# Pairing the small products of an attention edge stage differently on TensorE

### Which function is being tuned?

```python
def tensor_product(x_e, sh, w, C):
    acc = sh[:, 0:1] * (x_e @ C[:, 0, :])
    for s in range(1, S):                      # S = 9
        acc = acc + sh[:, s:s + 1] * (x_e @ C[:, s, :])
    return acc * w

def mlp2(x, w1, b1, w2, b2):
    return jax.nn.relu(x @ w1 + b1) @ w2 + b2
...
x_dst = tfn_features[edge_dst]
wk = mlp2(edge_features, k_w1, k_b1, k_w2, k_b2)
wv = mlp2(edge_features, v_w1, v_b1, v_w2, v_b2)
k = tensor_product(x_dst, edge_sh, wk, Cqk).reshape(-1, H, DQK)
v = tensor_product(x_dst, edge_sh, wv, Cv).reshape(-1, H, DV)
attn = jnp.einsum('ehd,ehd->eh', q[edge_src], k)
amax = jax.ops.segment_max(attn, edge_src, num_segments=n)
ex = jnp.exp(attn - amax[edge_src])
denom = jax.ops.segment_sum(ex, edge_src, num_segments=n)
alpha = ex / (denom[edge_src] + 1e-16)
upd = jax.ops.segment_sum(v * alpha[..., None], edge_src, num_segments=n)
```

### What does the change do?

The second product of the value weights is put right behind that of the key weights, in other rows and another bank (bO). The first edge product is made for two steps at once, in every second step: the features of one step lie in rows 0 to 63, those of the next in rows 64 to 127, and w1 is held twice; the second result goes to bS, which the head sum uses too. `ef` has two places for each half, and its load is issued two steps ahead. `wv` has two places. The running sums are turned after two further value products instead of before them, and the head sum follows directly behind. TensorE's loop goes over four steps instead of two.

```diff
--- before.py
+++ after.py
@@ -547,7 +547,7 @@
                 rst = sb(ctx, "rst", [P, 2, SC])
                 hid = sb(ctx, "hid", [P, 2, SC])
                 wk = sb(ctx, "wk", [P, SC])
-                wv = sb(ctx, "wv", [P, SC])
+                wv = sb(ctx, "wv", [P, 2, SC])
                 kw = sb(ctx, "kw", [P, SC])
                 qk = sb(ctx, "qk", [P, SC])
                 val = sb(ctx, "val", [P, 2, SC])
@@ -562,7 +562,8 @@
                 pairs += [(ck[D:P, j, :], a["Cqk"][2 * j + 1]) for j in range(ZPAIRS - 1)]
                 pairs += [(cv[0:D, j, :], a["Cv"][2 * j]) for j in range(ZPAIRS - 1)]
                 pairs += [(cv[D:P, j, :], a["Cv"][min(2 * j + 1, S9 - 1)]) for j in range(ZPAIRS)]
-                pairs += [(w1[D:P, 0:D], a["k_w1"]), (w1[D:P, D:2 * D], a["v_w1"]), (b1[0:D, :], a["k_b1"]),
+                pairs += [(w1[h * D:(h + 1) * D, k * D:(k + 1) * D], a[n]) for h in range(2) for k, n in enumerate(("k_w1", "v_w1"))]
+                pairs += [ (b1[0:D, :], a["k_b1"]),
                           (b1[D:P, :], a["v_b1"]), (w2[0:D, :], a["k_w2"]), (w2[D:P, :], a["v_w2"]),
                           (b2[:, 0:1], a["k_b2"]), (b2[:, 1:2], a["v_b2"]),
                           (headsum[:], a["headsum"])]
@@ -593,9 +594,6 @@
                                 sp.dma_start(idx[:, n, :], a["idx"][bass.ds(t + 2, 1)].rearrange("t p j -> p (t j)")).then_inc(idx_in[n].h, 16)
                             if known_lt(t, T):
                                 if known_ge(t, 2):
-                                    sp.wait_ge(h_ps.h, h_ps.at(t - 1))
-                                sp.dma_start(ef[D:P, par, :], a["ef"][:, bass.ds(t * SC, SC)]).then_inc(ef_in[par].h, 16)
-                                if known_ge(t, 2):
                                     sp.wait_ge(z_ok.h, z_ok.at(t - 1))
                                 sp.dma_start(sh[0:D, par, :, :], a["sh"][0:S9:2, bass.ds(t * SC, SC)].partition_broadcast(D)).then_inc(sh_in[par].h, 16)
                                 sp.dma_start(sh[D:P, par, 0:ZPAIRS - 1, :], a["sh"][1:S9:2, bass.ds(t * SC, SC)].partition_broadcast(D)).then_inc(sh_in[par].h, 16)
@@ -603,12 +601,18 @@
                                 if known_ge(t, 2):
                                     sp.wait_ge(arg_ok.h, arg_ok.at(t - 1))
                                 sp.dma_start(rst[:, par, :], edges(reset_add, t).partition_broadcast(P)).then_inc(rst_in[par].h, 16)
+                            if known_lt(t, T - 2):
+                                if known_ge(t, 2):
+                                    sp.wait_ge(h_ps.h, h_ps.at(t - 1))
+                                    nc.sync.sem_inc(S("sp_turn").h, 1)
+                                sp.dma_start(ef[D - D * par:P - D * par, (r + 3) // 2 % 2, :], a["ef"][:, bass.ds((t + 2) * SC, SC)]).then_inc(ef_in[par].h, 16)
                             if known_ge(t, 3):
                                 u = t - 3
                                 sp.wait_ge(o_ok.h, o_ok.at(u + 1))
                                 sp.dma_start(rows0[bass.ds(u * SC, SC), :].rearrange("(c p) w -> p c w", p=P),
                                              o[:, 1 - par, :, :]).then_inc(stored[1 - par].h, 16)
                         for t in range(2):
+                            sp.dma_start(ef[D - D * t:P - D * t, t, :], a["ef"][:, t * SC:(t + 1) * SC]).then_inc(ef_in[t].h, 16)
                             sp.dma_start(idx[:, t, :], a["idx"][t:t + 1].rearrange("t p j -> p (t j)")).then_inc(idx_in[t].h, 16)
                         run_ring(sp, body, T, after=3)
                         for j in range(2):
@@ -637,18 +641,31 @@
 
                     @block.tensor
                     def _(pe):
-                        def heads_in(t, par, i):
-
-                            pe.wait_ge(ef_in[par].h, ef_in[par].at((i + 1) * 16))
-                            if known_ge(t, 1):
-                                pe.wait_ge(hid_ok.h, hid_ok.at(t))
-                            nc.tensor.matmul(bH[:], w1[D:P, :], ef[D:P, par, :], start=True, stop=True).then_inc(h_ps.h, 1)
+                        def rows_in(t, par, i):
+
                             pe.wait_ge(x_got[par].h, x_got[par].at((i + 1) * (16 * CH)))
                             if known_ge(t, 1):
                                 pe.wait_ge(z_ok.h, z_ok.at(t))
                             for c in range(CH):
                                 mm = nc.tensor.transpose(bX[:, c * P:(c + 1) * P], gx[:, par, c, :], ident[:])
                             mm.then_inc(xT.h, 1)
+
+                        def hidden_in(t, par, i, slot):
+
+                            odd, even = slice(0, D), slice(D, P)
+                            if known_ge(t, 1):
+                                pe.wait_ge(ef_in[1].h, ef_in[1].at((i + 1) * 16))
+                                pe.wait_ge(hid_ok.h, hid_ok.at(t))
+                                if known_lt(t, T - 1):
+                                    pe.wait_ge(ef_in[0].h, ef_in[0].at((i + 2) * 16))
+                                    if known_ge(t, 2):
+                                        pe.wait_ge(arg_ok.h, arg_ok.at(t - 1))
+                                nc.tensor.matmul(bH[:], w1[odd, :], ef[odd, slot, :], start=True, stop=True).then_inc(h_ps.h, 1)
+                                if known_lt(t, T - 1):
+                                    nc.tensor.matmul(bS[:], w1[even, :], ef[even, slot, :], start=True, stop=True).then_inc(h_ps.h, 1)
+                            else:
+                                pe.wait_ge(ef_in[0].h, ef_in[0].at(16))
+                                nc.tensor.matmul(bH[:], w1[even, :], ef[even, slot, :], start=True, stop=True).then_inc(h_ps.h, 1)
 
                         def queries_in(t, par, i):
                             if known_ge(t, 1):
@@ -668,33 +685,37 @@
                                                       start=(j == first), stop=(j == last))
                             return mm
 
-                        def body(t, par, i):
+                        def body(t, r, k):
+                            par, i = r % 2, nth(r, k)
                             nxt = (t + 1, 1 - par, i + par)
                             mid = known_ge(t, 0) and known_lt(t, T)
                             if mid:
                                 pe.wait_ge(hid_ok.h, hid_ok.at(t + 1))
                                 if isinstance(t, int) and t == 1:
+                                    pe.wait_ge(wk_ok.h, wk_ok.at(1))
                                     pe.wait_ge(wv_ok.h, wv_ok.at(1))
                                 if known_ge(t, 2):
                                     pe.wait_ge(o_ok.h, o_ok.at(t - 1))
                                 nc.tensor.matmul(bW[:], w2[0:D, :], hid[0:D, par, :], start=True, stop=True).then_inc(wk_ps.h, 1)
+                                nc.tensor.matmul(bO[:], w2[D:P, :], hid[D:P, par, :], start=True, stop=True).then_inc(wv_ps.h, 1)
                             if known_lt(t, T - 1):
-                                heads_in(*nxt)
+                                rows_in(*nxt)
+                                if par == 0 or not known_ge(t, 0):
+                                    hidden_in(*nxt, (r + 2) // 2 % 2)
                             if mid:
-                                pe.wait_ge(wk_ok.h, wk_ok.at(t + 1))
-                                nc.tensor.matmul(bW[:], w2[D:P, :], hid[D:P, par, :], start=True, stop=True).then_inc(wv_ps.h, 1)
                                 pe.wait_ge(z_ok.h, z_ok.at(t + 1))
                                 if known_ge(t, 1):
                                     pe.wait_ge(kw_ok.h, kw_ok.at(t))
                                 contract(bK, ck, par, range(ZPAIRS)).then_inc(k_ps.h, 1)
                                 if known_ge(t, 1):
                                     pe.wait_ge(val_ok.h, val_ok.at(t))
-                                contract(bV, cv, par, (ZPAIRS - 1,))
+                                contract(bV, cv, par, (ZPAIRS - 1, 0, 1))
                             if known_ge(t, 1):
                                 pe.wait_ge(scanned.h, scanned.at(2 * t))
                                 if known_ge(t, 2):
                                     pe.wait_ge(o_ok.h, o_ok.at(t - 1))
                                 if mid:
+                                    pe.wait_ge(wk_ok.h, wk_ok.at(t + 1))
                                     pe.wait_ge(wv_ok.h, wv_ok.at(t + 1))
                                 for c in range(CH):
                                     nc.tensor.transpose(bO[:, c * P:(c + 1) * P], num[:, 1 - par, c * P:(c + 1) * P], ident[:])
@@ -703,15 +724,16 @@
                                 mm.then_inc(o_ps.h, 1)
                             if mid:
 
-                                contract(bV, cv, par, range(1))
                                 pe.wait_ge(qk_ok.h, qk_ok.at(t + 1))
                                 if known_ge(t, 1):
```

(25 more changed lines are left out.)

### What did one profiled run look like?

One profiled execution on the slowest core, in us unless ns is written; L12 is line 12 of the kernel. 1 busy time (PEld: TensorE's weight loads), 2 busy tenths in 40 slices (PEclk: granted clock), 3 DMA queues, 4 the chain that ended last, 5 costly groups with the idle time before them and its releaser, 6 DMA issues. The chain is left out here.

```text
span 6762.2 us, 113725 instructions
## 1 busy us (share of the span) xinstructions
PE 5475.7 (81%) x22651; PEld 3082.3 (46%) x22652; DVE 4569.2 (68%) x9744; ACT 1954.3 (29%) x5150; POOL 3160.1 (47%) x3241
## 2 busy tenths in 40 slices
PE   1999869999999999999994588888846647777775
PEld 0444334444444444444442466666523335555554
DVE  5999857887887887887884376677821136666664
ACT  0333212222222222222221000000010028777783
POOL 1000045555555555555551377777200027767770
PEclk9999979999999999999997577777878869999996
DMA  2333278888888888888881244444247723333330
GB/s 61 124 122 123 106 159 183 182 184 184 181 185 183 182 185 183 182 184 183 182 184 41 62 103 98 101 101 99 65 163 288 265 55 103 99 97 98 97 100 13
DMA packets 769772, 928.20 MB, mean 137 GB/s; under 512 B 220176, under 2 KB 514861, under 8 KB 769354
## 3 DMA queue, kind: packets, MB, share of 16 engines
q1 hardware_dynamic: 665764, 736.38, 41.6%
q0 software_dynamic: 103856, 190.18, 13.2%
HBM read 754.70 MB, written 171.39 MB: 137 GB/s over the span
## 5 line engine op out<-in xcount | busy, mean ns | idle before, releaser
L626 POOL DMA_INDIRECT gx<-tab_dup,idx x784 | 833.9, 1064 | 996.4 <-DMA idx<-in_idx 757.8
L1671 POOL DMA_INDIRECT gx<-tab_q,idx x784 | 745.0, 950 | 1017.0 <-DMA idx<-in_idx 723.4
L633 POOL DMA_INDIRECT gq<-tab_q,idx x784 | 740.5, 945 | 860.7 <-PE bank L658 680.5
L667 PE MATMUL bank<-z,cv 128*128 128x512 f32 (+1 forms) x1960 | 957.3, 602 | 0.0
L981 POOL DMA_INDIRECT gx<-tab,idx x784 | 749.7, 956 | 407.8 <-issue 228.0
L667 PE MATMUL bank<-z,ck 128*128 128x512 f32 (+1 forms) x1960 | 934.2, 614 | 0.0
L767 DVE TENSOR_TENSOR z<-bank,sh 128x2560 f32<-128x2560 f32 x196 | 553.7, 2825 | 195.6 <-PE bank L650 194.7
L1027 PE MATMUL bank<-msg,oh 128*96 128x260 f32 x1824 | 615.7, 497 | 45.1 <-DVE msg L1191 43.1
L667 PEld LDWEIGHTS bank<-z,ck 128*128 128x128 f32 (+1 forms) x1960 | 340.4, 189 | 580.9 <-issue 580.9
L1689 PE MATMUL bank<-vw,oe 128*128 (+1 forms) x1640 | 406.6, 332 | 200.6 <-issue 154.7
L1342 DVE TENSOR_SCALAR adj_hot<-adj_ramp,adj_key 128x400 f16<-128x400 f16 x1568 | 500.3, 319 | 0.0
(11 more groups left out here) (396 smaller groups left out, 9622.8 us busy)
## 6 DMA issues: line engine op xcount, KB each, us to landing
sh<-in_sh SPq DMA_DIRECT2D x196, 640.0 KB
ablk<-adj SPq DMA_DIRECT2D x36, 3200.0 KB, 19.3
sh<-in_sh SPq DMA_DIRECT2D x196, 512.0 KB
adj<-adj_acc SPq DMA_DIRECT2D x392, 200.0 KB, 1.9
dT<-dloc_row SPq DMA_DIRECT2D x401, 192.0 KB
rows<-o SPq DMA_DIRECT2D x196, 272.0 KB, 3.9
rst<-reset_add SPq DMA_DIRECT2D x196, 256.0 KB, 3.4
rows<-gx SPq DMA_DIRECT2D x196, 136.0 KB, 3.1
```

The lines of the kernel that those rows point to most:

```text
L626: nc.gpsimd.indirect_dma_start(out=gx[:, par, j, :], out_offset=None, in_=tab_dup, in_offset=bass.IndirectOffsetOnAxis(ap=idx[:, r, j:j + ...
L633: nc.gpsimd.indirect_dma_start(out=gq[:, par, j, :], out_offset=None, in_=tab_q, in_offset=bass.IndirectOffsetOnAxis(ap=idx[:, r, CH + j:C ...
L667: mm = nc.tensor.matmul(bankx[:], coef[r, j, :], z[r, par, j, :], start=(j == first), stop=(j == last))
L1671: nc.gpsimd.indirect_dma_start(out=gx[:, q, c, :], out_offset=None, in_=tab_q, in_offset=bass.IndirectOffsetOnAxis(ap=index, axis=0)).then ...
```

### How long did it take before?

| | before |
|---|---|
| median of 3 runs | 6757.57 us (6757.26 to 6758.26) |
| profiled execution | 6763.97 us |
| span of its core | 6762.2 us |
| TensorE busy (matmuls) | 5475.7 us, 81% |
| VectorE busy | 4569.2 us, 68% |
| ScalarE busy | 1954.3 us, 29% |
| GpSimd busy | 3160.1 us, 47% |
| HBM traffic | 926.1 MB, 137 GB/s over the span |

### Did it help?

The edit saved 2.2% of the run time.

The changed kernel takes 6610.13 us (6605.38 to 6613.67, 4 runs) against 6757.91 us before (4 runs): 148 us less, a ratio of 0.978 with a 95% interval of 0.9763 to 0.9797. The forecast was 6600 us, 6570 to 6690. The span of the profiled execution went from 6762.2 to 6609.5 us.

The account below looks back on a forecast made before the run. The prediction took TensorE to bound the edge stage at 13.7 us a step. A mean gain of 0.85 us over 196 steps, 167 us, less some 10 us for stage ends and transfers, gave 6600 us, 6570 to 6690.

Parts of the forecast that it names:

- The step that TensorE sets the pace: Edge stage, 13.7 us a step: TensorE is the limit, and on it alone pairs of steps become 2.05 us shorter.
- The step that without the first product the head sum can come only 0.38 us earlier: Steps without the first edge product: VectorE's scan limits the head sum, a moved value product fills the wait, about 1.2 us gained.
- The step that with the double first product TensorE stays the limit: Steps making the first edge product for two steps: TensorE limits, 0.5 us gained, head sum slightly later than now.
- The mean of 0.85 us, 167 us in all: Edge stage: mean gain of 0.85 us a step over 196 steps, 167 us.
- The term of some 10 us off for the stage's ends and the transfers: Some 10 us off the gain for stage ends and transfers, whose share of time goes from 0.83 to about 0.89.
- The strongest way to slower: Loads of sh land too late for z: pace stays 13.7 us, about 6787 us; chance 0.05 of slower by over 0.2%.

### Why was the prediction right?

The main cause of the 148 us (6757.91 to 6610.13): the value weights' second product no longer waits for ScalarE to empty a shared bank (0.50 us a step before, nothing after), the pairing of the small products takes one lone product of 1.05 us out of every two steps, and the TensorE time that this frees is not lost in a new wait, since value products now stand ahead of the turns of the running sums. Neither half does it. With the turns put back in their old place 6744.84 us were measured against 6764.97 us, 20 us less than before, and TensorE stood 1.0 us a step waiting for VectorE's scan; with the late turns alone the kernel took 7118.7 us. The larger part is the bank with the late turns: the kernel before with these two alone, no product made beside a new partner, took 6667.57 against 6762.5 us (95 us less); the first product for two steps at once brings some 54 us more, since the changed kernel with that product made singly took 6669.99 us (0.986 of before, against 0.978).

- *The step that TensorE sets the pace, and that 0.50 us of waiting and the 1.05 us of a lone half-row product go in every step while 1.05 us come back in every second*: right. The wait is gone from the trace, and with sh in time, in the kernel that loads 384 KB of it a step instead of 1280, TensorE was busy for 598.26 of 600 us. The Trainium skill, "TensorE: Matmul & The Clock Gate", section Part 3 on packing small matmuls, says that small products at different tile positions run at the same time in one array, and its section Why this matters for your kernels says that the gain of products of few rows is this concurrency, not a shorter single product; the trace agrees, with starts at 1999.69 and 1999.70, and 1.06 us for the pair (to 2000.75) where the lone product took 1.05 us. "TensorEngine Tiling (Array Packing)" of the Trainium skill, section Gotcha 1: PSUM Pressure, says that different row tiles cannot use one PSUM bank at once; the change writes the second of each pair to another bank, and no run here put both into one.
- *The step that without the first product the head sum can come only 0.38 us earlier, as early as VectorE allows, and that a value product moved ahead of it fills the wait, for 1.2 us gained*: right in mechanism, too small in size. That step takes 12.28 us, 1.4 us less. Its head sum starts 9.07 us after the step's start (2013.09 to 2022.16) instead of 9.70 (2008.12 to 2017.82), so 0.63 us earlier, and 0.05 us behind the end of qk, so VectorE's chain does bound it.
- *The step that with the double first product TensorE stays the limit, for 0.5 us gained with the head sum a little later*: the head sum comes 10.20 us after the step's start instead of 9.70, as said, but the step shown takes 13.40 us, 0.3 us less. With little of sh to load it takes 13.20 us, the 0.5 us of the forecast. The rest is the lateness of sh: z waits 1.15 us for it, so qk ends only at 2009.76 and holds back the head sum to 2009.89. The turns wait for the scan of num in 15 of the 155 steps only (8.5 us in all).
- *The mean of 0.85 us, 167 us in all*: the stage became 150 us shorter, 0.77 us a step, and the time fell by 148 us.
- *The term of some 10 us off for the stage's ends and the transfers*: too small, though the transfers' share of time rose less than reckoned, from 0.83 to 0.86 and not to 0.89. With 384 KB instead of 1280 KB of sh a step the changed kernel took 6572.08 us, about 43 us less, so late loads cost up to four times the allowance. That the sum came out near is in part luck: the short step's gain was 0.2 us too small, some 20 us over 98 steps, and the loads cost up to some 30 us more than allowed. Without the late loads the gain would have been up to 6765 - 6572 = 193 us.
- *The strongest way to slower, that sh no longer lands before z and the pace stays at 13.7 us*: the mechanism appeared, as a wait of 0.58 us a step, but cost only part of the gain.

### What carries over to other kernels?

Before pricing work taken off the engine that sets the pace, look at what it meets next: here, before the change, the turns of the sums began 0.20 us after the scan that they needed (2016.03 after 2015.83), so freed TensorE time ahead of them was worth 20 us until other work was moved in front. A reorder and the removal of a wait can each be useless or harmful alone and pay together, so test both halves. When the pace quickens, check the slack of every load against the new step, not its mean share of time.

### What was not expected of the hardware?

Turning the sums two products later, with the same work and nothing else changed, cost 354 us. Only part is the longer wait of the value weights' second product for its bank: 1.35 instead of 0.50 us a step. The rest goes with TensorE's clock. In 71 of the 128 steps that start between 1000 and 3000 us the granted clock falls from 1.00 to 0.50 (from 2.4 to 1.2 GHz) for 3.4 us, and those steps take 16.3 us; in the other 57 it stays at 1.00, and they take 14.6 us. So the fall costs 1.7 us in a step that has it, and the longer wait about 0.9 us in every step, against 13.7 us before.

What makes the clock fall in one step and not in the next is not shown. The wait is 1.30 to 1.40 us in both kinds of step: of two steps in a row, the one with a gap of 1.30 us took 16.26 us at a mean granted clock of 0.90, the one with a gap of 1.40 us took 14.65 us at 1.00. Gaps of 0.50 us in the kernel before never lowered the clock in the stage. With the changed kernel's turns put back, waits of 1.0 us a step in the mean left it at 1.00 but for one place, behind the longest wait between 1000 and 3000 us, whose rows are

```profile
1585.11 0.66 PE L721 MATMUL bank<-ident,num 128*128 128x128 f32 x4 [1.95 <-DVE num L803]
```

```profile
1587.00:1588.00 1.00, 1.00 (x2) 0.34 (x1) 0.00 (x0) 0.01 (x1) 0.69 (x2) 0.50 1.04 188
```
